# One root and one reciprocal for the scales of edge rows, and edge statistics set between the leaky quarters

### Which function is being tuned?

```python
deg = maximum(segment_sum(ones, dst, 100000), 1.0)
norm = deg ** -0.5
h = maximum(layernorm(x, eps=1e-5), 0.0)
msg = h[src] @ W1 + h[src] * h[dst] @ W2
msg = msg * (norm[src] * norm[dst])
h_N = segment_sum(msg, dst, 100000) + h @ W1
y = where(h_N >= 0, h_N, 0.2 * h_N)
out = x + y / maximum(sqrt(sum(y * y, axis=1)), 1e-12)
```

### What does the change do?

Before, d2 held output norms and degrees, and the variance of the edge rows had its own root. Now d2 holds, for each edge row, (m2 + eps * D) times spread, where spread is the degree (or 1) over D; one root and one reciprocal give the scale itself, in rd, which now has two buffers. On VectorE, sd's reciprocal rs and the product scs are gone, edge_spread is added, and the order within a step is another. ScalarE's root sd is gone, and its joint root dd stands ahead of copy_quarter(1) and relu_quarter(3). "..." marks what is left out.

```diff
-        sd = sb("sd", [P, 2 * TE])
-        rs = sb("rs", [P, 2, 2 * TE])
-        scs = sb("scs", [P, 2, 2 * TE])
+        spread = sb("spread", [P, 2, 2 * TE])
...
-        rd = sb("rd", [P, TD + 3 * TE])
+        rd = sb("rd", [P, 2, TD + 3 * TE])
...
+            dve.memset(spread[:], 1.0 / D)
...
-                last = dve.tensor_copy(nd[:, :, h], turned[4][:, h * P:h * P + Q])
+                last = dve.tensor_scalar(nd[:, :, h], turned[4][:, h * P:h * P + Q], 1.0 / D, None, ALU.mult)
...
                 dve.scalar_tensor_tensor(deg[:], cnt[:], 1.0, pe_x[:, 2 * RW:2 * RW + TE], ALU.max, ALU.add
                                          ).then_inc(dg_chain, 1)
                 dve.wait_ge(dg_chain, s(d + 1))
-                dve.tensor_tensor(d2[:, TD + TE:TD + 2 * TE], deg[:], ndf[:, bass.ds(s(d) * TE, TE)], ALU.mult
+                dve.tensor_tensor(spread[:, s.buf(d, 2), 0:TE], deg[:], ndf[:, bass.ds(s(d) * TE, TE)], ALU.mult
                                   ).then_inc(dg_done, 1)
+
+            def edge_spread(s, d):
+
+                dve.wait_ge(dg_done, s(d + 1))
+                dve.wait_ge(edge_bn_done, s(d + 1))
+                dve.scalar_tensor_tensor(d2[:, TD + TE:TD + 3 * TE], m2[:, s.buf(d, 2), TD:TS], EPS * D,
+                                         spread[:, s.buf(d, 2), :], ALU.add, ALU.mult).then_inc(d2_ready, 1)
+
+            def edge_bias(s, d):
+
+                dve.scalar_tensor_tensor(bia[:, s.buf(d, 2), :], mean[:, s.buf(d, 2), TD:TS], -1.0,
+                                         rd[:, s.buf(d - 1, 2), TD + TE:TD + 3 * TE], ALU.mult, ALU.mult
+                                         ).then_inc(affine_ready, 1)
 
             for half in range(2):
                 for k in range(2):
...
             for half in range(2):
                 for k in range(2):
                     count_one(Step(0, 0), 1, half, k)
-            dve.wait_ge(dd_ready, 1)
-            dve.reciprocal(rd[:], dd[:]).then_inc(rd_ready, 1)
             degrees(Step(0, 0), 1)
 
             def row_pair(s, d, at, rows):
...
 
                 b, e = s.buf(-2), s.buf(-2, XBUFS)
                 for t in range(first, last):
-                    dve.scalar_tensor_tensor(oe[:, b, t, :], ye[:, b, t * D:(t + 1) * D], rd[:, TD + t:TD + t + 1],
+                    dve.scalar_tensor_tensor(oe[:, b, t, :], ye[:, b, t * D:(t + 1) * D], rd[:, s.buf(0, 2), TD + t:TD + t + 1],
                                              xd[:, e, t, :], ALU.mult, ALU.add)
 
             def out_dense(s, first, last):
...
                 b = s.buf(-2)
                 for t in range(first, last):
                     f = slice(t * D, (t + 1) * D)
-                    row = dve.scalar_tensor_tensor(xo[:, s.buf(-2, 2), f], ybuf[:, b, f], rd[:, t:t + 1],
+                    row = dve.scalar_tensor_tensor(xo[:, s.buf(-2, 2), f], ybuf[:, b, f], rd[:, s.buf(0, 2), t:t + 1],
                                                    xin[:, b, f], ALU.mult, ALU.add)
                 if last == TD:
                     row.then_inc(f_done, 1)
...
             stats_dense(Step(0, 0), 0, 0, TD, 0)
             for k in range(4):
                 stats_edges(Step(0, 0), 0, k)
+            edge_spread(Step(0, 0), 0)
             stats_guard(Step(0, 0), 0)
             for k in range(2):
                 mean_rest(Step(0, 0), 0, k)
+            dve.wait_ge(dd_ready, 1)
+            dve.reciprocal(rd[:, 1, :], dd[:]).then_inc(rd_ready, 1)
+            dve.wait_ge(rd_ready, 1)
+            edge_bias(Step(0, 0), 0)
 
             def do(s, i):
                 if has(i, -1):
...
                         start = agg[:, hp, TE * P - 1:TE * P]
                     dve.tensor_tensor_scan(agg[:, h, :], same[:, b, :], pe_s[:], start, ALU.mult, ALU.add
                                            ).then_inc(scan_done, 1)
-                if has(i, 0):
-
-                    e, h = s.buf(0, XBUFS), s.buf(0, 2)
-                    dve.wait_ge(sd_ready, s(1))
-                    if has(i, -2):
-                        dve.wait_ge(relu_done, s(-1))
-                    dve.reciprocal(rs[:, h, :], sd[:]).then_inc(rs_chain, 1)
                 if has(i, -1):
                     hh = s.buf(-1, 2)
                     dve.wait_ge(scan_done, s())
                     dve.wait_ge(hdt_done, s())
                     dve.tensor_tensor(prod[:, hh, :], agg[:, hh, :], hdt[:, hh, :], ALU.mult).then_inc(prod_done, 1)
-                if has(i, 0):
-                    dve.wait_ge(rs_chain, s() * 2 + 1)
-                    dve.wait_ge(rd_ready, s(1))
-                    dve.tensor_tensor(scs[:, h, :], rs[:, h, :], rd[:, TD + TE:TD + 3 * TE], ALU.mult).then_inc(rs_chain, 1)
-                    dve.wait_ge(rs_chain, s() * 2 + 2)
-                    dve.scalar_tensor_tensor(bia[:, h, :], mean[:, h, TD:TS], -1.0, scs[:, h, :], ALU.mult, ALU.mult
-                                             ).then_inc(affine_ready, 1)
+                    dve.wait_ge(u_evac, s() * NQ)
                 if has(i, -1):
-                    dve.wait_ge(u_evac, s() * NQ)
                     leaky_quarter(s, 0)
+                if has(i, 1):
+                    stats_edges(s, 1, 0)
                 if has(i, 2):
                     count_one(s, 2, 0, 0)
                 if has(i, -1):
                     leaky_quarter(s, 1)
+                if has(i, 1):
+                    stats_edges(s, 1, 1)
                 if has(i, 2):
                     count_one(s, 2, 0, 1)
-                if has(i, -2):
-
-                    dve.wait_ge(ss_done, s(-1))
-                    dve.tensor_tensor(d2[:, 0:TD + TE], ss[:, s.buf(-2), :], guard[:, s.buf(-2), :], ALU.max
-                                      ).then_inc(d2_ready, 1)
-                if has(i, 1):
-                    if has(i, -1):
-                        dve.wait_ge(mt_done, s())
-                    stats_dense(s, 1, 0, 4, i)
                 if has(i, -1):
                     leaky_quarter(s, 2)
                 if has(i, 1):
-                    stats_dense(s, 1, 4, 8, i)
+                    stats_edges(s, 1, 2)
+                if has(i, 1):
+                    stats_edges(s, 1, 3)
+                if has(i, -2):
+
+                    dve.wait_ge(ss_done, s(-1))
+                    norms = dve.tensor_tensor(d2[:, 0:TD + TE], ss[:, s.buf(-2), :], guard[:, s.buf(-2), :], ALU.max)
+                    if not has(i, 1):
+                        norms.then_inc(d2_ready, 1)
+                if has(i, 1):
+                    edge_spread(s, 1)
                 if has(i, -1):
                     leaky_quarter(s, 3)
-                if has(i, 1):
-                    stats_dense(s, 1, 8, TD, i)
+                if has(i, 1) and has(i, -1):
+                    dve.wait_ge(mt_done, s())
+                if has(i, 1):
+                    stats_dense(s, 1, 0, 6, i)
                 dve.wait_ge(dd_ready, s(2))
-                dve.reciprocal(rd[:], dd[:]).then_inc(rd_ready, 1)
-                if has(i, 1):
-                    stats_guard(s, 1)
-                    mean_rest(s, 1, 0)
-                if has(i, -2):
-                    dve.wait_ge(rd_ready, s(2))
+                if has(i, -1):
+                    dve.wait_ge(relu_done, s())
+                dve.reciprocal(rd[:, s.buf(0, 2), :], dd[:]).then_inc(rd_ready, 1)
+                if has(i, 1):
+                    stats_dense(s, 1, 6, 8, i)
+                dve.wait_ge(rd_ready, s(2))
+                if has(i, 1):
+                    edge_bias(s, 1)
+                if has(i, -2):
                     if has(i, -6):
                         dve.wait_ge(scattered[s.buf(-2)], s.dma(-6, TE))
                         dve.wait_ge(late_stored[s.buf(-2)], s.dma(-6))
                     if has(i, -4):
                         dve.wait_ge(out_stored[s.buf(-4)], s.dma(-4))
-                for k in range(4):
-                    if has(i, -2):
-                        if k < 2:
-                            out_edges(s, k * 2, k * 2 + 2)
-                        else:
-                            out_dense(s, k * 2 - 4, k * 2 - 2)
-                    if has(i, 1):
-                        stats_edges(s, 1, k)
-                        if k == 0:
-                            mean_rest(s, 1, 1)
-                for k in range(2):
-                    if has(i, -2):
-                        out_dense(s, 4 + 3 * k, 7 + 3 * k)
-                    if has(i, 2):
-                        count_one(s, 2, 1, k)
-                if has(i, -2):
-                    out_dense(s, 10, 13)
+                if has(i, -2):
+                    out_edges(s, 0, 2)
+                if has(i, 1):
+                    stats_dense(s, 1, 8, 12, i)
+                if has(i, -2):
+                    out_edges(s, 2, 4)
+                if has(i, 1):
+                    stats_dense(s, 1, 12, 16, i)
+                if has(i, -2):
+                    out_dense(s, 0, 2)
+                if has(i, 1):
```

(48 more changed lines are left out.)

### What does the profiler show before the change?

The page is one execution under the profiler, slowest core; times in us unless marked ns, Lnnn a source line. Parts: engine busy times, 40 slices in busy tenths (PEclk is TensorE's granted clock), DMA queues, the critical chain, the costliest instruction groups (busy, mean ns, idle before and its releaser), DMA issues.

```text
span 899.2 us, 20692 instructions
## 1 busy us (share of the span) xinstructions
PE 677.2 (75%) x5565; PEld 585.9 (65%) x5565; DVE 837.4 (93%) x2882; ACT 775.0 (86%) x3094; POOL 663.1 (74%) x694
## 2 busy tenths in 40 slices
PE   1298888878768878878787878887878878877720
PEld 1287776767756767767676767776766767766610
DVE  6678999999999999999899999999999999999980
ACT  0289999999999999999799999998999999998950
POOL 1777778788788788778778778788788778753471
PEclk9999899988998999989799988988998988899965
DMA  2911664665665665665664675674675675754432
GB/s 66 318 50 47 220 236 162 217 230 172 228 220 174 228 222 178 228 221 181 236 207 175 212 244 174 212 252 168 211 248 169 218 246 175 224 207 148 165 141 62
DMA packets 68804, 172.85 MB, mean 192 GB/s; under 512 B 14385, under 2 KB 34516, under 8 KB 62436
## 3 DMA queue, kind: packets, MB, share of 16 engines
q1 hardware_dynamic: 49870, 135.41, 44.4%
q0 software_dynamic: 18816, 36.08, 12.0%
HBM read 96.89 MB, written 77.04 MB: 193 GB/s over the span
## 4 chain that ended last, share of the span: by engine, by line
DVE 75%; issue 10%; ACT 4%; DMA 3%; PE 3%; DVEq 1%; SPq 1%; POOL 0%; POOLq 0%; ACTq 0%
DVE bst L792 20%; DVE xo L847 20%; DVE ybuf L855 9%; DVE cjk L764 7%; DVE agg L879 5%; DVE oe L839 5%; DMA xin<-in_x 3%; DVE ye L963 3%; ACT junk L1016 1%; DVE bst L833 1%; DVE scs L896 1%; PE pt L1158 1%; DVE rd L927 1%; PE pu L1174 1%; DVE d L776 1%
## 5 line engine op out<-in xcount | busy, mean ns | idle before, releaser
L482 POOL DMA_INDIRECT out<-oe,sstage x196 | 225.1, 1148 | 60.0 <-issue 55.0
L477 POOL DMA_INDIRECT xs<-in_x,stage x196 | 212.5, 1084 | 53.3 <-issue 47.8
L1174 PE MATMUL pu<-w,ct 128*128 128x128 f32 x1568 | 226.5, 295 | 25.0 <-ACT ct L1000 25.0
L477 POOL DMA_INDIRECT xd<-in_x,stage x196 | 200.3, 1022 | 59.7 <-issue 59.7
L1016 ACT ACTIVATE junk<-ybuf 128x128 bf16<-128x128 f32 x784 | 234.1, 308 | 0.0
L847 DVE SCALAR_TENSOR_TENSOR xo<-ybuf,rd,xin 128x128 f32<-128x128 f32 x784 | 226.6, 341 | 0.0
L1174 PEld LDWEIGHTS pu<-w,ct 128*128 128x128 f32 x1568 | 198.6, 202 | 38.8 <-ACT ct L1000 29.7
L1016 ACT ACTIVATION_READ_ACCUMULATOR junk<-ybuf 128x1 f32 x784 | 155.6, 199 | 0.0
L1158 PE MATMUL pt<-ident,xin 128*128 128x128 f32 x784 | 143.4, 314 | 4.2 <-issue 4.2
L792 DVE BATCH_NORM_STATS2 bst<-xin 128x6 f32<-128x256 f32 x392 | 143.0, 416 | 1.3 <-DMA xin<-in_x 1.0
L855 DVE SCALAR_TENSOR_TENSOR ybuf<-ybuf 128x512 f32<-128x512 f32 x196 | 132.5, 678 | 0.0
(11 more groups left out here) (146 smaller groups left out, 1236.7 us busy)
## 6 DMA issues: line engine op xcount, KB each, us to landing
xin<-in_x SPq DMA_DIRECT2D x96, 512.0 KB, 4.1
out<-xo SPq DMA_DIRECT2D x48, 1024.0 KB, 9.0
srow<-src_rows SPq DMA_DIRECT2D x49, 256.0 KB
edge_rows<-oe SPq DMA_DIRECT2D x49, 256.0 KB
same<-same_segment SPq DMA_DIRECT2D x49, 128.0 KB, 6.2
xs<-in_x,stage POOLq DMA_INDIRECT x196, 7.0
xd<-in_x,stage POOLq DMA_INDIRECT x196
out<-oe,sstage POOLq DMA_INDIRECT x196
```

Source lines behind the costliest of these rows:

```text
L477: pool.indirect_dma_start(out=to, out_offset=None, in_=rows, in_offset=bass.IndirectOffsetOnAxis(ap=index, axis=0), bounds_check=limit, oo ...
L482: pool.indirect_dma_start(out=out, out_offset=bass.IndirectOffsetOnAxis(ap=index, axis=0), in_=rows, in_offset=None, bounds_check=row_limi ...
L1174: last = pe.matmul(pu[:, q % 2, f], ct[:, q % 2, f], w1[:], start=True, stop=True)
```

### How fast was the old version?

| what | value |
|---|---|
| time, median of 3 | 905.2 us |
| profiled execution's own time | 900.92 us |
| its span | 899.2 us |
| granted TensorE clock | 0.908 |
| busy: DVE / ACT / PE / POOL | 93% / 86% / 75% / 74% |
| 400 to 800 us, busy: DVE / ACT / PE | 393.07 / 372.36 / 326.67 us |
| same window, PE idle for turn_means | 44.0 us in 24 waits |
| same window, ACT idle ahead of sd | 12.0 us in 23 waits |
| same window, DVE: scans of agg / dd reciprocals | 24 / 23 |

### Faster or slower?

New time over old: 1.0124, so slower.

The changed kernel takes 915.81 us (median of 10 runs, 911.88 to 917.63), the kernel before 904.28 us (10 runs beside them). The ratio is 1.0124, with a 95% interval of 1.0105 to 1.0142: the change makes the kernel 1.2%, some 11.5 us, slower. The profiled executions have spans of 911.8 and 899.2 us.

The account below looks back on a forecast made before the run. The prediction took VectorE to bound the kernel: 0.27 - 0.2 = 0.07 us gained per step, or 0.15 with shorter chains, 3.5 to 7.5 us over 49 steps. Taking 5, it predicted 900 us, range 893 to 914.

Parts of the forecast that it names:

- VectorE bounds the kernel: Middle window of the kernel before: VectorE is busy 393 of 400 us, ScalarE 372, and a step takes some 16.7 us.
- the removed reciprocal was hidden: VectorE's rs starts 0.08 us before the scan's end, prod 0.04 us after it, so removing rs is worth nothing.
- a step gains 0.07 to 0.15 us, 5 us in all: VectorE, per step: 0.27 us saved less 0.2 us for spread and bias; 3.5 to 7.5 us over 49 steps, 5 taken.
- shorter chains: VectorE, per step: shorter dependency chains may close some of its 0.3 us idle time, raising the gain to 0.15 us.
- the late means would not bind: Remainders of the means move from about 9 to near 12.7 us after the scan; their ring should not bind.
- a ring of dependencies: From remainders over ScalarE's squares, signs, rows, root and reciprocal to the next remainders: about 15.7 us, some 0.9 under a step.
- The way to the other side: The ring from remainders to next remainders takes 17.1 us, each step 0.4 us longer, about 925 us; chance of slower 0.20.
- the joint root now waits for the edge statistics: ScalarE's joint root, at 516.62 before, now waits for the edge statistics, near 6.1 us after the scan.

### Why was the prediction wrong?

**The main cause of the measured outcome.** The means of the dense rows go to TensorE in parts, and in the changed kernel VectorE writes the last of these parts, the second remainder, behind two pairs of edge output rows and three of dense ones. TensorE turns the means 12.7 us after the scan instead of 9.7 and stands idle for 4.1 us ahead of that in 19 of the 49 steps, for long stretches in every other one. Behind that gap its clock is granted at 0.50 (1.2 GHz of 2.4), the transposes and products take 1.8 times as long, the lookup whose result VectorE counts starts 6.9 us after the turn instead of the 4.0 behind a short gap, and VectorE, which bounds the kernel, waits about 1 us for it. Over the profiled run VectorE's idle time ahead of its counts grew by 14.2 us, and the span by 12.6. With 12 products that nothing reads put in the gap of each step, the order unchanged and the means just as late, the kernel took 901.9 us (0.998 of the kernel before) at a granted clock of 1.00 behind the turn; with the statistics and the first remainder set ahead of the output rows, and the second behind their first pair, it took 902.4 us (0.9985).

**That VectorE bounds the kernel** was right: it is 98% busy in the middle of the kernel before, and the loss appears as its idle time.

**That the removed reciprocal was hidden** under the scan was right: 1.31 us from scan to product before and after.

**That a step gains 0.07 to 0.15 us, 5 us in all,** was a term too large. Gone are 0.27 us from the product of the scales to the first leaky quarter. But the output norms and the spread took 0.28 us together, where the norms alone had taken 0.11, as the spread reads the edge statistics that end just ahead of it; the bias took 0.06; and the guard and the remainders, which had run in the shadow of the big reciprocal, now cost 0.08 to 0.09 us each between rows (217.02 to 217.10 us the guard, 217.67 to 217.76 and 218.29 to 218.37 the remainders), together 0.05 us more than before. The sum, 0.27 less 0.17, 0.06 and 0.05, is nothing. Nor did shorter chains close any of the 0.3 us that VectorE stands idle in a step: with the gap filled it is busy for 690.6 of the 700 us from 100 to 800 us, as in the kernel before. With the clock's loss taken away the rest of the change is worth 1.4 us by the ratio of 0.9985 (interval up to 1.0) or 1.8 us by that of 0.998, and only against a kernel before that also carries such products (906.3 us) does it look like more.

**That the late means would not bind** was the step that failed. The forecast saw the remainders move from about 9 to 12.7 us after the scan, added up a ring of dependencies from them back to the next remainders of 15.7 us, 0.9 us under a step, and held that it had slack. It saw that TensorE already waits for the means, but put the effect of a longer wait on TensorE's clock at nothing, without a reason; and it followed the ring over ScalarE's squares and the root, where the wait that appeared ended with TensorE's lookup for the count. At full clock the slack was there: with the gap filled, the equally late means cost nothing. At half clock the part from the turn to the lookup alone is 3 us longer (6.94 us against 3.99).

**The way to the other side** that the forecast named, this ring closing at 17.1 us with 925 us in all, pointed to the right place and the wrong reason. It would have struck every step by 0.4 us. The steps alternate instead over most of the kernel, 17.7 and 16.6 us, and from 88 to 172 us, where they don't, each takes 16.6. As the rows of the alternating stretch read: after a half-rate step TensorE runs late, so its next gap is only 1.4 us, the clock stays full, it catches up, and the long gap is back.

**That the joint root now waits for the edge statistics** was right, and the forecast rightly gave it no price: in the kernel of 902.4 us ScalarE waits 44.9 us for the root's input between 100 and 800 us, with no loss.

The Trainium skill, "TensorE: Matmul & The Clock Gate", Part 1, says that TensorE's clock is gated to 1.2 GHz when it has idled and goes to 2.4 GHz when it is kept busy. By that rule a gap can cost clock by itself, and this trace agrees: 0.50 behind the gap of 4.1 us, 1.00 behind the one of 1.4 us.

### What carries over to other kernels?

Before an instruction that another engine waits for is set later, look at that engine's existing wait: if it is TensorE, price not only the latency but also the work behind the gap at half clock, and follow that work to the engine that waits for it. Two small instructions that vanish from the bounding engine are worth only what their neighbours' starts show, and small ones that sat in the shadow of a longer dependency start to cost when they are moved out of it. A few products that nothing reads, put in the gap, are a cheap test of whether a clock, and not the order, took the time.

### What did the runs show of the hardware?

More work on TensorE made the kernel faster: 5565 matmul records and 915.8 us without the 12 added products in each step, 6693 and 901.9 us with them.

A fall of the clock needs no gap of 4 us. In the changed kernel with the means early it also fell behind waits of 2.1 us (granted clock 0.58 from 506.4 to 510.5 us), and cost nothing since VectorE didn't wait for what came late. In the kernel before with 6 added products in each step it fell behind two short waits: TensorE worked from the turn on at a granted clock of 1.00 (506 to 512 us), stood idle for 0.95 and then for 0.82 us, and was granted 0.50 from 512 to 517 us. Timeline of TensorE:

```profile
510.30 1.16 PE L1174 MATMUL pu<-w,ct 128*128 128x128 f32 x8 [0.95 <-ACT ct L1000]
512.28 0.83 PE L1131 MATMUL pe_x<-ftab,ge 128*128 128x196 f16 x4 [0.82 <-DVE deg L773]
512.90 1.06 PE L1158 MATMUL pt<-ident,xin 128*128 128x128 f32 x4
```

The change with its late means cost 11.5 us in the new order (turn 12.7 to 13.7 us after the scan) and late means alone 88 us in the old one (14.4 to 15.4 us), where they were moved by about as much in the order of the work and the waits pushed them further. Without the loss of clock they cost nothing in the new order and 29 us in the old one (933.4 us with 12 added products, granted clock 0.99 from 100 to 800 us). So the cost of a late hand-over belongs to the order around it and can't be carried from one to another.
